# Another order of VectorE's and ScalarE's work in the last two attention tiles

## What was changed

On ACT, the exponent of the last but one tile's second half goes ahead of the copies of U1 and V2. On DVE, the sums of that half go ahead of three of the four z2; these three then stand behind the first clip, the first maxima and the second clip of the last tile. The low heads of the last but one tile go ahead of the last tile's last sums. No operation is added or taken away.

```diff
@@ ACT, last_tiles
                 copy_probs(j - 1, 1, 1, (2,))
+                exponent(j, 0, 1)
                 act.activation(u1_r[:, 0, :, :], u1_f, ACT.Copy).then_inc(u1_hi, 1)
                 act.activation(v2_r[:, 0, :], v2_f, ACT.Copy).then_inc(v2_hi, 1)
-                exponent(j, 0, 1)
                 heads_high(j - 1, 1)
@@ DVE, last_tiles
                 clip(j, 0, 1)
                 maxima(j, 0, 1)
                 sums(j, 0, 0)
-                for t in range(UB - 1):
-                    norm_z2(0, 0, t)
+                norm_z2(0, 0, 0)
+                sums(j, 0, 1)
                 heads_low(j - 1, 1)
                 y_sum(j - 1, 0, 1)
                 turned_z2(0, 0, 0)
-                sums(j, 0, 1)
 
                 clip(j, 1, 0)
-                norm_z2(0, 0, UB - 1)
+                norm_z2(0, 0, 1)
                 maxima(j, 1, 0)
+                norm_z2(0, 0, 2)
                 turned_z2(0, 0, 1)
                 y_sum(j - 1, 1, 0)
                 clip(j, 1, 1)
+                norm_z2(0, 0, 3)
                 turned_z2(0, 0, 2)
                 maxima(j, 1, 1)
                 sums(j, 1, 0)
                 turned_z2(0, 0, 3)
                 y_sum(j - 1, 1, 1)
+                heads_low(j, 0)
                 sums(j, 1, 1)
-                heads_low(j, 0)
 
                 p1_low(0, 0)
```

## What the kernel has to compute

```python
def attn(query, key_value):
    q, k, v = heads(query @ Wq + bq), heads(key_value @ Wk + bk), heads(key_value @ Wv + bv)
    a = softmax(clip(einsum('bhqd,bhkd->bhqk', q, k) * D ** -0.5, -1e4, 1e4), axis=-1)
    return einsum('bhqk,bhkd->bqhd', a, v).reshape(B, Nq, 512) @ Wo + bo

def ffn(x):                      # U1 512x128, V1 128x2048, U2 2048x128, V2 128x512
    return gelu(x @ U1 @ V1 + b1) @ U2 @ V2 + b2

x = x + attn(layernorm(x), ctx)
x = x + ffn(layernorm(x))
```

## Where the time went without the edit

| | |
|---|---|
| time, median of 3 | 557.11 us (557.04 to 557.64) |
| the profiled execution | 556.12 us, span 554.3 us |
| PE busy | 544.9 us (98%) |
| DVE busy | 476.4 us (86%) |
| POOL busy | 372.4 us (67%) |
| ACT busy | 311.1 us (56%) |

### Profiler output for the unedited kernel

One profiled execution on the slowest core, in us unless ns is written; L12 is line 12 of the kernel. 1 busy time (PEld: TensorE's weight loads), 2 busy tenths in 40 slices (PEclk: granted clock), 3 DMA queues, 4 the chain that ended last, 5 costly groups with the idle time before them and its releaser, 6 DMA issues.

```text
span 554.3 us, 12050 instructions
## 1 busy us (share of the span) xinstructions
PE 544.9 (98%) x4818; PEld 463.1 (84%) x4818; DVE 476.4 (86%) x694; ACT 311.1 (56%) x524; POOL 372.4 (67%) x295
## 2 busy tenths in 40 slices
PE   8999999999999999999998999999999999999997
PEld 8998889888988898889886777888888888888885
DVE  5799989888988898889899678989889897978694
ACT  4665454445544555454455646757575757666563
POOL 1788776778777877786678456747484756565581
PEclk9999999999999999999999999999999999999999
DMA  8432452231223123233412130031121212101012
GB/s 323 171 88 72 128 222 89 97 102 57 93 96 115 45 92 97 101 132 132 136 56 85 70 114 1 19 105 48 66 87 59 76 73 80 58 20 58 20 57 95
DMA packets 25695, 50.36 MB, mean 91 GB/s; under 512 B 2984, under 2 KB 3368, under 8 KB 25256
## 3 DMA queue, kind: packets, MB, share of 16 engines
q1 hardware_dynamic: 25352, 49.07, 25.7%
q10 hardware_dynamic: 288, 0.52, 0.3%
HBM read 32.49 MB, written 16.78 MB: 89 GB/s over the span
## 4 chain that ended last, share of the span: by engine, by line
PE 88%; DVE 4%; DMA 2%; POOL 2%; ACT 2%; issue 1%; SPq 0%; DVEq 0%; POOLq 0%
PE bank L1060 52%; PE ps_s L1060 15%; PE bank L1138 6%; PE ps_s L1112 5%; PE bank L1154 5%; PE bank L1185 2%; DMA fw<-in_Wv 2%; PE bank L1081 2%; POOL ss L433 1%; DVE ssum L846 1%; PE bank L1203 1%; DVE hs_r L901 1%; DMA xs<-in_x 0%; ACT ss L603 0%; ACT qt L555 0%
## 5 line engine op out<-in xcount | busy, mean ns | idle before, releaser
L524 POOL TENSOR_TENSOR hs_r<-ss,hs_r 128x512 fp32r<-128x512 f32 x63 | 88.5, 1404 | 91.5 <-ACT hs_r L754 91.5
L667 ACT ACTIVATE ss<-ps_s,once 128x512 f32<-128x512 f32 x128 | 88.0, 689 | 65.1 <-PE ps_s L1060 61.6
L1060 PE MATMUL ps_s<-p1t_r,v_r 128*128 128x512 f32 x384 | 111.1, 398 | 0.0
L1060 PE MATMUL bank<-hs_r,u_r 128*128 128x512 f32 x381 | 107.2, 390 | 0.0
L433 POOL TENSOR_TENSOR ss<-ss,smax 128x1232 f32<-128x1232 f32 x32 | 74.9, 2340 | 34.4 <-DVE smax L841 34.4
L1060 PE MATMUL bank<-zt_r,wqo_r 128*128 128x256 f32 x768 | 97.8, 283 | 0.1
L1060 PE MATMUL bank<-wqo_r,ot_r 128*128 128x512 f32 x384 | 95.5, 398 | 0.0
L1060 PEld LDWEIGHTS bank<-zt_r,wqo_r 128*128 128x128 f32 x768 | 91.8, 188 | 1.4 <-issue 0.3
L1060 PEld LDWEIGHTS bank<-hs_r,u_r 128*128 128x128 f32 x381 | 71.4, 188 | 15.7 <-DVE hs_r L901 0.2
L1060 PEld LDWEIGHTS bank<-wqo_r,ot_r 128*128 128x128 f32 x384 | 69.8, 188 | 13.8 <-issue 0.2
L1060 PEld LDWEIGHTS ps_s<-p1t_r,v_r 128*128 128x128 f32 x384 | 69.8, 188 | 13.4 <-issue 0.4
(11 more groups left out here) (97 smaller groups left out, 817.2 us busy)
## 6 DMA issues: line engine op xcount, KB each, us to landing
xs<-in_x SPq DMA_DIRECT2D x64, 256.0 KB, 3.2
y_between<-xs SPq DMA_DIRECT2D x32, 256.0 KB, 2.0
fw<-y_between SPq DMA_DIRECT2D x4, 1024.0 KB, 5.6
xs<-y_between SPq DMA_DIRECT2D x4, 1024.0 KB, 5.4
out<-fw SPq DMA_DIRECT2D x16, 256.0 KB, 2.0
out<-xs SPq DMA_DIRECT2D x15, 256.0 KB, 2.0
xs<-in_Wo SPq DMA_DIRECT2D x1, 1024.0 KB, 8.4
fw<-in_v SPq DMA_DIRECT2D x1, 1024.0 KB, 5.2
```

What stands on the lines that cost most here:

```text
L524: pool.tensor_tensor(hs[:, c % 4, 1, :], hg[:, c % 4, :], hs[:, c % 4, 0, :].bitcast(F32), ALU.subtract)\
L667: act.activation(hg[:, c % 4, :], ps_s[:, c % 4, :], ACT.Gelu_apprx_tanh, bias=b1_c[:, c:c + 1]).then_inc(h_gelu, 1)
L1060: mm = pe.matmul(ps, lhs(a), rhs(c), start=first and i == 0, stop=last and i == len(PASSES) - 1)
```

## Forecast, written ahead of the run

TensorE was taken to bound the kernel, so only its 1.5 us of idle gaps could return; less a 0.3 us wait, some 1.2 us gained, giving 555.9 us, range 555.4 to 556.9.

## On the chip

The edit hardly moved the run time (-0.36%).

The kernel after the change took 554.94 us (median of 7 executions, 554.49 to 555.81), the kernel before 557.04 us beside it (7 executions, 556.19 to 557.64): a ratio of 0.9964, with a 95% interval of 0.9953 to 0.9975. It is faster, by 1.4 to 2.6 us. The forecast was 555.9 us and 555.4 to 556.9, so the sign is right and the time lies outside the range.

What follows compares the result with a forecast made beforehand.

Steps and rivals of the forecast that it cites:

- the change closes its breaks: TensorE, last two tiles: earlier sums close the 0.18 and 0.45 us gaps, earlier low heads the 0.76 us one.
- POOL's normalisation: On POOL: with sums (0, 1) moved into DVE's idle time, it can normalise some 2.8 us earlier.
- the price of the z2: On DVE, before the last low z2 copy: three z2 take 2.3 us where one took 1.07; copy 0.3 to 0.4 earlier.
- The feared case: Each z2 takes 2.1 us beside POOL's long operations; U1's product starts over 2 us late, time about 558.5 us.
- the later last normalisation: On POOL, last tile: it comes about 0.6 us later, at 307.6 us, just before TensorE wants it near 308.
- the idle brackets as the ceiling: TensorE's four idle gaps, last two tiles: together 1.5 us, 0.27% of the time, the most the change can give back.
- the wait that stays: Ahead of U1's product: TensorE, 0.6 us ahead, waits 0.3 us for the last low z2 copy.

## Review

### Why the time fell by more than predicted

**The main cause of the gain.** On DVE, the low heads of the last but one tile no longer wait behind the last tile's last sums (they start at 302.04 us instead of 303.71), and TensorE's turned probabilities no longer wait for them. With this move alone the stretch from the last tile's first scores to the FFN's first product with U2 took 30.83 us instead of 31.88, 1.05 us less, and the kernel 0.9984 of its time (0.9972 to 0.9996). All the rest of the change is worth 0.58 us of the same stretch. Together they gave 1.61 of the 2.1 us that were timed, and everything behind the stretch kept its length of 237 us.

**Right: TensorE sets the pace, and the change closes its breaks.** In the trace, the two breaks near 293 and 294.7 us and the one near 304 us are gone, as forecast, and TensorE's later work keeps what was gained. POOL's normalisation ahead of the first of them began 3.2 us earlier (287.18 instead of 290.40), where 2.8 was forecast.

**Right: the price of the z2.** Forecast were 2.3 us for the three that now lie in the last tile; they took 0.54 + 0.54 + 1.07 = 2.15 us. The last low z2 copy came 0.51 us earlier for a forecast 0.3 to 0.4. The feared case, each z2 held up for 2.1 us by POOL's long operations, did not come. It was priced too low: three z2 at 2.1 us in place of one at 1.07, less 1.6 us of sums, would make the copy some 3.6 us later (an estimate from these figures), and the forecast put the case at 1.4 us over the time before.

**Right, but by a narrow margin: the later last normalisation does no harm.** It was forecast to end near 307.6 us and ended at 307.56; TensorE took its result up at 307.65 without a wait. TensorE was expected there only near 308, so the margin was 0.09 us and not 0.4: had TensorE come earlier by more than that, it would have waited here. POOL's timeline of the kernel after:

```profile
305.04 1.92 POOL L441 TENSOR_TENSOR ss<-ss,rsum 128x1024 f32<-128x1024 f32 x1 [1.07 <-DVE rsum L848]
306.92 0.64 POOL L444 TENSOR_TENSOR ss<-ss,rsum 128x256 f32<-128x256 f32 x1
```

**Wrong: the idle brackets as the ceiling.** The prediction added up the idle times that the timeline puts in brackets, 0.18 + 0.45 + 0.1 + 0.76 = 1.5 us, and called that the most that could come back. Read from start to start, the same breaks cost more. From the last tile's second scores to the turned probabilities it is 1.31 us before and 1.06 after: 0.25 for a bracket of 0.18. From those to the third turned z2 it is 1.55 and 0.93: 0.62 for 0.45. From the weighed values to U1's product it is 2.07 before, and 1.89 in the run with the z2 in their old places, where TensorE had no wait there: 0.18 for 0.11. From U1's product to the last tile's first turned probabilities it is 3.74 and 2.84, and from those to the next product 0.91 and 0.79: 1.02 for 0.76. That makes 2.07 us where the brackets hold 1.50.

Most of the difference is overlap. In the kernel after, the eight transposes at 292.90 are shown with a length of 1.09 us, yet the next instruction starts 0.93 us after them, 0.16 us before their shown end. Such an overlap, 0.07 us at two of the four places and 0.16 at the other two, exists only without a break, and a break loses it. At the last break 0.12 us more comes from the transposes themselves, which follow each other more slowly behind it (0.91 for 0.79); why is not shown. The Trainium skill (TensorE: Matmul & The Clock Gate, "Step-by-step: what each phase is for") says of single matmuls that the drain of one overlaps the fill of the next, which an isolated one can't hide. The trace fits this, with 0.07 to 0.26 us per break beside its bracket; that the drain is what is lost it can't show, since a matmul's end is modelled.

**Wrong in size: the wait that stays.** TensorE waits 0.50 us for the last low z2 copy, not 0.3. The copy was not late; TensorE came 0.89 us earlier (its weighed values start at 297.79 instead of 298.68) where 0.6 was forecast, since the breaks ahead had cost more than their brackets. Start to start the wait is 2.46 - 1.89 = 0.57 us. So 2.07 less 0.57 is 1.50, and the other starts in the stretch bring the rest of the 1.61 us, instead of the forecast 1.5 less 0.3.

**Outside the range: the gain and the time it was taken from.** The time came out 0.96 us below the forecast. Of this, 0.41 us is the gain, 1.61 us in the stretch for a forecast 1.2. That alone would have left the time inside the range, at 557.11 - 1.61 = 555.50 us. The other 0.55 us goes with the starting time of 557.11 us, the median of three executions, which was taken as exact. In 28 later executions the kernel before had a median of 556.49 us, while the kernel after stayed at 554.94 and 554.92, so the two medians stood 1.57 us apart, not 2.1. What moved the kernel before stays open. The traces show one source of such scatter, TensorE's wait of 0 to 1.4 us for the load of Wv; whether it moved the timed medians is not shown. Nor does the timing rule out a gain above 1.61 us, as the ratio in the later executions, 0.9965, was nearly the first one, 0.9964; the traces show no place for one.

**Spreading the z2 bought nothing by itself.** With the four z2 in their old places and all else changed, the stretch took 30.22 us, as short as with the whole change, and the kernel 555.20 us, 0.3 us longer than with the whole change, with intervals that overlap. DVE then spends 1.2 us more on z2, and TensorE waits 0.40 us for the earlier low heads near 288 us in place of the 0.50 us ahead of U1's product. The exponent's move ahead of ACT's copies was not tried alone.

### What to carry to other kernels

Price a break of a pipelined engine from start to start, against the same pair of instructions where they run without one: here the brackets held 1.50 us and the starts 2.07. Where an engine runs its list in order, look for a result that another engine waits for behind one that nobody needs yet; one swap of that kind gave 1.05 of the 1.61 us. A gain of 0.3% is near the scatter of single executions, so a forecast of that size needs a range that also allows for the starting time. And a stretch bounded by two of TensorE's starts, measured in each trace, tells parts apart that the timing can't.

### What the runs showed of the hardware

A z2 takes 0.54 us when POOL idles as it starts. When POOL is running an operation, the z2 ends about 0.28 us after that operation, whatever is left of it; so it was for every such z2 in the six traces, with lengths from 0.85 to 2.15 us. In the kernel after, the z2 at 294.91 takes 1.07 us beside a POOL operation that ends at 295.69; the one at 291.79 starts ahead of POOL's subtraction and takes 0.54 us, and it is then POOL's operation that is long, 2.49 us instead of 2.25. That z2 stands in DVE's list right behind the maxima that release the subtraction, and in all three traces with this order it starts 0.16 us ahead of it and takes 0.54 us. POOL's timeline:

```profile
291.95 2.49 POOL L433 TENSOR_TENSOR ss<-ss,smax 128x1232 f32<-128x1232 f32 x1 [2.26 <-DVE smax L841]
294.40 1.29 POOL L454 TENSOR_TENSOR xs<-xs,bias_row 128x512 f32<-128x512 f32 x1
298.01 2.25 POOL L433 TENSOR_TENSOR ss<-ss,smax 128x1232 f32<-128x1232 f32 x1 [2.31 <-DVE smax L841]
```

The Trainium skill (SBUF — State Buffer, "SBUF: two separate sides") describes a port pair that VectorE's faster modes and GpSimd hold in turn, each for a whole instruction. The trace agrees: whichever starts first keeps its length, and the other is the longer one.
